# Keeping a transposed input only as high and low parts, with v from three one-pass products

**Trace summary.** The page is one execution under the profiler, slowest core; times in us unless marked ns, Lnnn a source line. Parts: engine busy times, 40 slices in busy tenths (PEclk is TensorE's granted clock), DMA queues, the critical chain, the costliest instruction groups (busy, mean ns, idle before and its releaser), DMA issues. The chain is left out here.

```text
span 1796.8 us, 58969 instructions
## 1 busy us (share of the span) xinstructions
PE 1668.0 (93%) x22405; PEld 1226.1 (68%) x22405; DVE 1345.0 (75%) x2969; ACT 1170.1 (65%) x2209; POOL 923.0 (51%) x828
## 2 busy tenths in 40 slices
PE   1689999999999999999999999999999999999985
PEld 1457677777777767777777776777777777677664
DVE  3767888777788877788877778887777888777652
ACT  0457766667776666676666677666667766666743
POOL 5335555455555545555544555554555555455333
PEclk9789999999999999999999999999999999999988
DMA  2332223443223333322334332233433223432220
GB/s 64 95 97 67 77 77 107 107 108 85 76 81 85 108 107 97 89 78 75 96 108 108 96 81 78 79 101 107 108 85 81 80 80 108 107 106 75 58 65 24
DMA packets 265072, 157.70 MB, mean 88 GB/s; under 512 B 16034, under 2 KB 264611, under 8 KB 264868
## 3 DMA queue, kind: packets, MB, share of 16 engines
q1 hardware_dynamic: 264868, 154.47, 31.9%
HBM read 35.40 MB, written 16.78 MB: 29 GB/s over the span
## 5 line engine op out<-in xcount | busy, mean ns | idle before, releaser
L577 ACT ACTIVATE prob<-bank_s 128x512 f32<-128x512 f32 x512 | 304.9, 595 | 124.1 <-PE bank_s L989 120.5
L410 POOL TENSOR_TENSOR parts<-rest,parts 128x512 bf16<-128x512 f32 x128 | 150.0, 1172 | 315.5 <-ACT parts L517 315.5
L989 PEld LDWEIGHTS bank_s<-q_st,k_st 99*128 99x128 bf16 (+1 forms) x4096 | 188.6, 100 | 80.4 <-issue 27.5
L989 PE MATMUL bank_s<-q_st,k_st 99*128 99x64 bf16 (+1 forms) x4096 | 207.4, 194 | 0.0
L983 PE MATMUL bank_s<-mask_b,ident_b 128*128 128x512 bf16 x512 | 199.6, 390 | 4.3 <-DMA q_st<-neg_p 4.3
L446 ACT ACTIVATE v_own<-bank_p 128x256 f32<-128x256 f32 x128 | 48.3, 377 | 222.2 <-PE bank_p L907 221.4
L400 POOL TENSOR_SCALAR x_in<-x_in,mv,rstd 128x256 f32<-128x256 f32 x128 | 189.9, 1491 | 5.8 <-POOL rstd L392 5.8
L457 ACT ACTIVATE sq<-qk 128x512 f32<-128x512 f32 x128 | 151.2, 1181 | 52.0 <-DVE qk L664 52.0
L685 DVE TENSOR_REDUCE smax<-bank_o 128x4 f32<-128x512 f32 x256 | 166.8, 683 | 4.4 <-PE bank_o L967 4.4
L685 DVE TENSOR_REDUCE smax<-bank_s 128x4 f32<-128x512 f32 x256 | 166.4, 680 | 4.6 <-PE bank_s L967 4.6
L355 POOL TENSOR_TENSOR gate<-gate,rest 128x512 f32<-128x512 f32 x64 | 80.0, 1269 | 149.4 <-ACT rest L484 149.4
(11 more groups left out here) (132 smaller groups left out, 4416.3 us busy)
## 6 DMA issues: line engine op xcount, KB each, us to landing
q_st<-parts SPq DMA_DIRECT2D x384, 128.0 KB, 2.5
k_st<-parts SPq DMA_DIRECT2D x384, 128.0 KB, 2.5
x_in<-x SPq DMA_DIRECT2D x32, 512.0 KB, 4.0
x<-x SPq DMA_DIRECT2D x32, 512.0 KB, 3.8
out<-x SPq DMA_DIRECT2D x32, 512.0 KB, 3.0
q_st<-neg_p SPq DMA_DIRECT2D x96, 16.0 KB, 2.1
xT<-wqkT SPq DMA_DIRECT2D x1, 512.0 KB
w_v<-wvT SPq DMA_DIRECT2D x1, 256.0 KB
```

Of the source, the lines that this page charges most:

```text
L410: nc.gpsimd.tensor_tensor(parts[:, 2, :, P * t:P * t + P], rest[t % 2][:, :, :], parts[:, 1, :, P * t:P * t + P], ALU.subtract)\
L577: nc.scalar.activation(prob[n % 3][:, :, :].rearrange("p h q -> p (h q)"), bank_s[n % 2][:, :], ACT.Exp).then_inc(prob_ready, 1)
L989: last = nc.tensor.matmul(dst[P - (hi - lo):P, WINDOW * j:WINDOW * j + WINDOW], k[0:ROWS, h, lo:hi], q[0:ROWS, h, WINDOW * i:hi], start=Fa ...
```

**Timings so far.**

- time, median of 3 runs: 1796.91 us (1796.06 to 1797.23)
- the profiled execution: 1798.65 us, span 1796.8 us
- TensorE (PE): busy 1668.0 us, 93% of the span, mean granted clock 0.982 of full
- VectorE (DVE): busy 1345.0 us, 75%
- ScalarE (ACT): busy 1170.1 us, 65%
- GpSimd (POOL): busy 923.0 us, 51%
- `bank_p<-w_v,xT` on TensorE: 512 records, 141.0 us, mean 398 ns
- `xT<-bank_t` on ScalarE: 64, 38.2 us, mean 597 ns
- `xT_lo<-xT,xT_hi` on GpSimd: 64, 81.1 us, mean 1268 ns

**Computes.**

```python
def attention(x, wq, bq, wk, bk, wv, bv, wo, bo, qn, kn):      # x: layer-normed, 32 x 512 x 256, float32
    q = rmsnorm(heads(x @ wq.T + bq), qn)                       # 16 heads of 16
    k = rmsnorm(heads(x @ wk.T + bk), kn)
    v = heads(x @ wv.T + bv)
    scores = where(allowed, q @ k.T / 4, -inf)                  # causal, window of 64
    return merge(softmax(scores) @ v) @ wo.T + bo

def ffn(x, W_r, W_k, W_v, mu_r, mu_k):                          # x: layer-normed
    x_prev = shift_by_one_token(x)
    r = sigmoid((mu_r * x + (1 - mu_r) * x_prev) @ W_r.T)
    k = relu((mu_k * x + (1 - mu_k) * x_prev) @ W_k.T) ** 2
    return r * (k @ W_v.T)

x = x + attention(layernorm(x), ...)
out = x + ffn(layernorm(x), ...)
```

**Patch.**

`xT` is gone. ScalarE copies each bank once, as the high part; VectorE subtracts that from the bank itself for the low part (`low_xT`), once ahead of the last `attended` and once between the first two `gate_kv`. `w_v` is split into high and low parts at the start, as the other weights are, by two more VectorE operations, and v becomes three one-pass products for each of the two feature halves. The raw weights are loaded into other tiles, and the waits on TensorE and ScalarE name the new producers.

```diff
--- before.py
+++ after.py
@@ -85,7 +85,8 @@
         w_qk_lo = sb("w_qk_lo", [P, KT, 2 * D], FP32R)
         w_k_hi = sb("w_k_hi", [P, KT, D], FP32R)
         w_k_lo = sb("w_k_lo", [P, KT, D], FP32R)
-        w_v = sb("w_v", [P, KT, D])
+        w_v_hi = sb("w_v_hi", [P, KT, D], FP32R)
+        w_v_lo = sb("w_v_lo", [P, KT, D], FP32R)
         w_o = sb("w_o", [P, KT, D])
         w_r = sb("w_r", [P, KT, D])
         w_f = sb("w_f", [P, KT, D])
@@ -107,7 +108,6 @@
 
 
         x_in = sb("x_in", [P, TILES, D])
-        xT = sb("xT", [P, KT, L])
         xT_hi = sb("xT_hi", [P, KT, L], FP32R)
         xT_lo = sb("xT_lo", [P, KT, L], FP32R)
         qk = sb("qk", [P, TILES, 2 * D])
@@ -148,7 +148,7 @@
 
         xk = gate[:, :, :].rearrange("p (k a) d -> p k (a d)", k=KT)
 
-        w_qk, w_k = xT, xr[:, :, 0:D]
+        w_qk, w_k, w_v = x2T[:, :, 0:L], xr[:, :, 0:D], xr[:, :, D:2 * D]
         st1 = sb("st1", [P, TILES, 6])
         mv1 = sb("mv1", [P, TILES, 2])
         rstd1 = sb("rstd1", [P, TILES])
@@ -184,8 +184,8 @@
         bo_ready, mixed, kvr_ready, o_turned, o_inverse, o_normed, oT_ready, x1_ready = sems(
             "bo_ready", "mixed", "kvr_ready", "o_turned", "o_inverse", "o_normed", "oT_ready", "x1_ready")
 
-        xT_ready, sq_ready, v_ready, part0_ready, part1_ready, neg0_ready, neg1_ready = sems(
-            "xT_ready", "sq_ready", "v_ready", "part0_ready", "part1_ready", "neg0_ready", "neg1_ready")
+        sq_ready, v_ready, part0_ready, part1_ready, neg0_ready, neg1_ready = sems(
+            "sq_ready", "v_ready", "part0_ready", "part1_ready", "neg0_ready", "neg1_ready")
         x2T_ready, halves_ready, relu_ready, kact_ready, gate_ready, prob_ready = sems(
             "x2T_ready", "halves_ready", "relu_ready", "kact_ready", "gate_ready", "prob_ready")
 
@@ -411,12 +411,6 @@
                                                 parts[:, 1, :, P * t:P * t + P], ALU.subtract)\
                             .then_inc(part2_ready, 1)
 
-                if lead:
-                    for k in range(KT):
-
-                        pool.wait_ge(xT_hi_ready, e.after(KT, k + 1))
-                        nc.gpsimd.tensor_tensor(xT_lo[:, k, :], xT[:, k, :], xT_hi[:, k, :].bitcast(FP32), ALU.subtract)\
-                            .then_inc(xT_lo_ready, 1)
                 if attend:
 
                     count = held(pool, s.after(TILES, TILES))
@@ -589,11 +583,8 @@
                         act.wait_ge(xT_done, e.after(KT, k + 1))
                         if k == 0:
                             if past(count := e.after(TILES, 0)):
+                                act.wait_ge(qk_done, count)
                                 act.wait_ge(v_done, count)
-                        nc.scalar.activation(xT[:, k, :], bank_t[k][:, :], ACT.Copy).then_inc(xT_ready, 1)
-                        if k == 0:
-                            if past(count := e.after(TILES, 0)):
-                                act.wait_ge(qk_done, count)
                         nc.scalar.activation(xT_hi[:, k, :], bank_t[k][:, :], ACT.Copy).then_inc(xT_hi_ready, 1)
 
             act.wait_ge(dve_consts, 1)
@@ -629,7 +620,7 @@
                 const(nc.vector.memset(v_mix[i][:, :, :, HD:HD + 1], 1.0))
                 const(nc.vector.memset(v_mix[i][0:WINDOW, 0, :, :], 0.0))
 
-            for w, w_hi, w_lo in ((w_qk, w_qk_hi, w_qk_lo), (w_k, w_k_hi, w_k_lo)):
+            for w, w_hi, w_lo in ((w_qk, w_qk_hi, w_qk_lo), (w_k, w_k_hi, w_k_lo), (w_v, w_v_hi, w_v_lo)):
                 const(nc.vector.tensor_copy(w_hi[:, :, :], w[:, :, :]))
                 const(nc.vector.tensor_tensor(w_lo[:, :, :], w[:, :, :], w_hi[:, :, :].bitcast(FP32),
                                               ALU.subtract))
@@ -751,6 +742,12 @@
                 nc.vector.scalar_tensor_tensor(gate[:, t, :], gate[:, t, :], 1.0, kv_bank[t][:, 0:D],
                                                ALU.add, ALU.mult).then_inc(kvr_ready, 1)
 
+            def low_xT(e, k):
+
+                dve.wait_ge(xT_hi_ready, e.after(KT, k + 1))
+                nc.vector.tensor_tensor(xT_lo[:, k, :], bank_t[k][:, :], xT_hi[:, k, :].bitcast(FP32), ALU.subtract)\
+                    .then_inc(xT_lo_ready, 1)
+
             def stats_1(e, t):
 
                 if t == 0:
@@ -858,10 +855,14 @@
                             residual(s, t - 1, bank_p[(t - 1) % 2])
                             if t > 1:
                                 residual_stats(s, t - 2)
+                    if lead and n == BANKS - 1:
+                        low_xT(e, 0)
                     if attend and n % 4 == 3:
                         attended(s, t)
                 if ffn:
                     gate_kv(g, 0)
+                if lead:
+                    low_xT(e, 1)
                 if ffn:
                     gate_kv(g, 1)
                 if attend:
@@ -932,7 +933,13 @@
                 if t == 0:
                     if past(count := s.after(TILES, -TILES)):
                         pe.wait_ge(kvr_ready, count)
-                token_product(bank_p[1][:, 0:D], lambda k: xT[:, k, P * t:P * t + P], w_v, True, v_done)
+                for k in range(KT):
+                    for x_half, w_half in ((xT_hi, w_v_hi), (xT_hi, w_v_lo), (xT_lo, w_v_hi)):
+                        last = nc.tensor.matmul(
+                            bank_p[1][:, 0:D], x_half[:, k, P * t:P * t + P], w_half[:, k, :],
+                            start=(k == 0 and x_half is xT_hi and w_half is w_v_hi),
+                            stop=(k == KT - 1 and x_half is xT_lo))
+                last.then_inc(v_done, 1)
 
             def scores_a(s, n):
 
@@ -1065,7 +1072,7 @@
                         pe.wait_ge(xn2_ready, g.after(TILES, TILES))
 
                         if front:
-                            pe.wait_ge(xT_hi_ready, f.after(KT, KT))
+                            pe.wait_ge(xT_lo_ready, f.after(KT, KT))
                         else:
                             pe.wait_ge(relu_ready, g.after(KT, 0))
                             if attend:
```

**Effect.** The edit hardly moved the run time (+0.36%).

| | median | lowest to highest | runs |
|---|---|---|---|
| before | 1796.91 us | 1796.06 to 1798.15 | 11 |
| after | 1803.31 us | 1799.19 to 1807.36 | 11 |

The ratio after to before is 1.0036, 95% interval 1.0028 to 1.0043: the change made the kernel slower by a third of a per cent, and its runs spread over 8 us where those of before spread over 2. The profiled run took 1803.52 us, with a span of 1801.3 us.

What follows compares the result with a forecast made beforehand. The prediction took TensorE, busy 93% of the span, and the VectorE chain ending its one real stop as the bound; about -0.2 us for some 31 sequences, -7 us, plus a bit over 1 us at the start, gave 1790 us (1778 to 1808).

Steps and rivals of the forecast that it cites:

- six one-pass matmuls of 256 columns: TensorE's new v product: 0.66 to 0.78 us for six if weight loads hide, saving 0.08 to 0.20 us a tile.
- The strongest counter-case: v product's weight loads take 0.19 us each, unhidden: six make 1.14 us, 0.28 us more a tile, kernel near 1830 us.
- the first tile's gain: v product's saving before TensorE's 1.49 us stop is lost; three other tiles give 0.24 to 0.60 us a sequence.
- VectorE's two subtractions: Up to 0.68 us each ahead of the last residual addition; beyond 0.97 us idle, 0.2 to 0.4 us delays TensorE's stop.
- The sum of -0.2 us a sequence: TensorE's gain less VectorE's delay: about -0.2 us for each of some 31 sequences, -7 us.
- a bit over 1 us back at the start: Splitting w_v at the start costs a bit over 1 us, set against the gain of -7 us.
- its own two ranges: Per sequence: 0.24 to 0.60 us gained on TensorE by three tiles, 0.2 to 0.4 us lost to VectorE's delay.
- only TensorE's time after the stop and VectorE's chain count: In steady state, only TensorE's time after its 1.49 us stop and delays to the VectorE chain ending it matter.

**Why the prediction was wrong.**

The main cause, shown: the change makes TensorE's program longer, so that the code of its loop, one turn of which handles two sequences, is fetched in 13 packets of 16 KB a turn in place of 12. In nine of the 13 turns that jump back, the fetch that the jump waited for began only after the branch that closes the loop had begun; the branch ended 2.4 to 3.0 us after that fetch began and took 3.0 to 4.2 us in place of some 0.45 us. With the same kernel and only the loop moved by 160 instructions, by small matmuls in the idle time at the start, 12 packets were fetched a turn, no branch took over 0.48 us, and the kernel took 1789.51 us beside 1796.37 us of the kernel before. So the placement cost about 14 us (1803.31 less 1789.51) and turned a gain of 0.4% into a loss of 0.4%. With none of the change, the kernel before with its loop moved by 80 instructions fetched 13 packets a turn, had four late branches and took 1798.55 us beside 1796.37 us. The changed kernel with its loop moved by 100 instructions fetched 12 a turn and had no late branch, and still took 1804.66 us, because a fetch now fell in each turn among transfers that TensorE waits for, which cost it 12.5 us. Whether the 13th packet matters or the place of the branch just behind the head of a packet is not separated: no run had one without the other.

- **That six one-pass matmuls of 256 columns need 0.66 to 0.78 us, since their weight loads hide: right.** They follow each other by 0.12 us, 0.7 us for six, where the float32 product took 0.86 us. The strongest counter-case, loads that take their whole 0.19 us, did not happen.
- **That the first tile's gain is lost in the stop that follows: right in kind.** With the loop moved by 160, the stop for VectorE at the transposes of the normalised residual (`kact`) is mostly 1.55 to 1.66 us, where before it was mostly 1.38 to 1.49 us.
- **That VectorE's two subtractions delay that stop's end by 0.2 to 0.4 us: somewhat too dear.** From the first transposes of `x_in` to those of `kact` it is 12.02 us with the loop moved by 160 (910.17 to 922.19) and 11.89 us before (913.28 to 925.17): 0.13 us later. The subtractions' records are 0.67 and 0.68 us, but the next operation starts 0.6 us after each.
- **The sum of -0.2 us a sequence and a bit over 1 us back at the start, 1790 us: right for the steady turn, and partly luck in the total.** With the loop moved by 160 a turn takes 105.07 us, against 105.56 us before (819.61 to 925.17), and 11 of its 13 turns lie between 104.9 and 105.2 us: 0.2 to 0.3 us a sequence. The sum itself was loose: the middles of its own two ranges, 0.42 us gained and 0.30 us lost, leave 0.12 us and not 0.2, and 31 times 0.2 us is 6.2 and not 7. The first bias matmul of TensorE starts at 24.24 us after the change, and at 23.05 us before, so the start cost 1.2 us. That this kernel's 1789.51 us meet the forecast has another part that was not in it. Of the 8.7 us between the profiled spans of before and of this kernel (1796.8 and 1788.1), the loop gave 4.5 us, the stretch ahead of it cost 1.5, and the one behind it gave 5.7. In that last one the kernel before has a stop of 3.11 us, which ended 2.5 us after an instruction packet began:

```profile
819.61 1.09 PE L900 MATMUL bank_t<-ident,kact 128*128 128x128 f32 x8 [1.49 <-DVE kact L655]
...
913.28 0.66 PE L900 MATMUL bank_t<-ident,x_in 128*128 128x128 f32 x4
...
1664.23 1.22 PE L907 MATMUL bank_p<-w_v,xT 128*128 128x256 f32 x2 [3.11 <-issue]
```

- **That only TensorE's time after the stop and VectorE's chain count: the step that failed.** It left out that TensorE's program grows by 32 records a turn (2903 to 2935) and is fetched by DMA in every turn, and gave the jump at the end of the loop no price. In the nine late turns the branch lost 28.7 us in all (their records less 0.45 us each); the stop of 1.65 us for VectorE in the body behind each vanished, 14.9 us together. The turns themselves show what was left: the first four distances between branches are 105.0 us, and the nine behind them together 18.3 us longer than nine of those. From the head of the loop to its last branch it was 1488.3 us, against 1473.7 us with the loop moved by 160, two turns of which took 106.7 us. The clock is in that: in the 5 us after the jump the granted clock was 0.50 to 0.69 in five of the nine turns, and those are the five longest.

The Trainium skill, page "Runtime: NRT & Kernel Launch", section "Instruction fetch mechanics", says that instructions are refilled in blocks of 16 KiB, 256 instructions, and that a taken branch whose target isn't held forces a fetch before execution goes on. The trace agrees with the block's size, 16.4 KB a packet, and with the stall, 3.0 to 4.2 us at the late branches; how many instructions a packet holds no run shows.

What stays open: why the fetch came in time in the first four turns and late in the next nine. Transfers of `q_st` and `k_st` fill the stretch ahead of it in both; whether they hold the fetch up wasn't tried. That the spread of the runs comes from a varying number of late turns is likely and was not seen run by run.

**What to carry to other kernels.**

When an engine's loop is fetched anew in every turn, as here with 12 or 13 packets, count instructions as well as time: look for "issue" stops at the head of the loop and for a change in the number of instruction packets. Before a small loss is put down to a change, move the loop by some instructions in an idle stretch ahead of it and time it again. Moving it is no cure in itself, since it moves every other fetch too.

**What the runs showed of the hardware that was not expected.**

- A taken closing branch of TensorE took 0.35 to 0.50 us when its fetch had begun 2.1 us or more ahead of it, and 3.0 to 4.3 us when the fetch began 0.6 to 1.9 us after it, ending 2.4 to 3.0 us after the fetch began; it took 0.09 us where it fell through. The Trainium skill, page "Advanced Engine Details and Errata", section "Control Flow Timing", has about 108 ns for a compare-and-branch; the trace is near that only where the branch falls through, and the fast taken branch took three to five times as long.
- With the loop of the changed kernel moved by 100 instructions, small transfers with a single 16 KB instruction packet among them landed after 2.9 us in place of 2.1 us, and TensorE waited 1.04 us for them. Such a wait, of 0.61 to 1.21 us, came in all 14 turns of that loop, each time with a packet; in the loops of before, of the changed kernel and of the one moved by 160 no packet fell there, and there was no such wait.
- After some of the stops at the branch TensorE's granted clock fell. In the changed kernel the stop of 2.90 us that ended at 1028.96 us was followed by a mean of 0.66, partly at the lower level of 1.2 GHz, and the longest, of 3.18 us, by 5 us at that level; after stops of 2.25 us and of 2.74 us it stayed at 1.00, and after one of 2.32 us it fell to 0.67. The view of stretches shows some of it (us, busy us of each engine, granted clock, DMA share, GB/s):

```profile
922.80:927.80 5.00, 4.99 (x53) 4.11 (x55) 4.67 (x7) 2.34 (x5) 2.73 (x4) 1.00 0.25 81
1022.00:1029.00 7.00, 4.10 (x23) 3.22 (x21) 5.87 (x19) 0.60 (x1) 2.17 (x4) 1.00 0.71 193
1029.00:1034.00 5.00, 5.00 (x34) 4.02 (x35) 3.44 (x5) 1.56 (x4) 2.02 (x3) 0.66 0.35 117
1034.00:1040.00 6.00, 6.00 (x78) 4.66 (x79) 4.97 (x9) 4.26 (x7) 2.51 (x2) 1.00 0.26 87
1136.90:1141.90 5.00, 4.96 (x20) 3.82 (x22) 2.64 (x4) 0.38 (x1) 1.80 (x3) 0.50 0.53 182
```
